# Corner values of a sampled attention: one tensor_reduce on VectorE and a copy on ScalarE in place of three additions on VectorE

### What is the reference?

```python
def one(im, x0, x1, y0, y1, wx0, wx1, wy0, wy1):
    def g(yi, xi):
        valid = ((yi >= 0) & (yi < Hi) & (xi >= 0) & (xi < Wi)).astype(im.dtype)
        v = im[:, jnp.clip(yi, 0, Hi - 1), jnp.clip(xi, 0, Wi - 1)]
        return v * valid[None]
    return g(y0, x0) * (wy0 * wx0)[None] + g(y0, x1) * (wy0 * wx1)[None] + g(y1, x0) * (wy1 * wx0)[None] + g(y1, x1) * (wy1 * wx1)[None]
...
k_sel = _grid_sample_zeros(k, grid)
v_sel = _grid_sample_zeros(v, grid)
...
kw, vw = (to_win(k_sel), to_win(v_sel))          # windows of 8 x 8, 4 heads of 16 channels
dots = jnp.einsum('wnqd,wnkd->wnqk', q, kw) * SCALE
dots = dots + bias.transpose(2, 0, 1)[None]
attn = jax.nn.softmax(dots, axis=-1)
out = jnp.einsum('wnqk,wnkd->wnqd', attn, vw)
out = jnp.einsum('bchw,oc->bohw', to_image(out), proj_w) + proj_b[None, :, None, None]
```

### Which lines change?

Before, VectorE added corners 2 and 3 onto corners 0 and 1 inside `M` (128 x 512) and then wrote the sum of the two remaining corners into the diagonal blocks of `vals` by two additions (64 x 256 each). After, one tensor_reduce on VectorE sums the four corners, read with the corner as the innermost index, into a new tile `vsum` (128 x 256, two buffers). ScalarE copies the halves of `vsum` into the diagonal blocks of `vals` in the next round, between the masked keys (`KM`) and the exponentials; TensorE then waits for this copy.

```diff
+        self.vsum = [m.sb(f"vsum{i}", [P, GATHERS * HD]) for i in range(2)]
...
@@ scalar
             pace.upto(n + .125)
+            if w < NGROUP:
+                act.wait_ge(self.kv_ready, w + 1)
+                if w >= VS:
+                    act.wait_ge(self.o_ready, w - VS + 1)
+                for p2 in range(2):
+                    r = slice(p2 * Q, (p2 + 1) * Q)
+                    last = act.activation(self.vals[w % VS][r, p2, :, 0:HD], self.vsum[w % 2][r, :].rearrange("p (n d) -> p n d", d=HD), ACT.Copy)
+                last.then_inc(self.vals_ready, 1)
             if 0 <= u < NGROUP:
                 act.wait_ge(self.s_ready, u + 1)
...
@@ tensor
                 pe.wait_ge(self.pt_ready, v + 1)
-                pe.wait_ge(self.kv_ready, v + 1)
+                pe.wait_ge(self.vals_ready, v + 1)
...
@@ vector
         def values(w):
             dve.wait_ge(self.samples_used, w + 1)
-            dve.tensor_tensor(M[:, 0:2, 1, :, :], M[:, 0:2, 1, :, :], M[:, 2:4, 1, :, :], ALU.add).then_inc(self.summed, 1)
-            dve.wait_ge(self.summed, w + 1)
-            if w >= VS:
-                dve.wait_ge(self.o_ready, w - VS + 1)
-            for p2 in range(2):
-                r = slice(p2 * Q, (p2 + 1) * Q)
-                last = dve.tensor_tensor(self.vals[w % VS][r, p2, :, 0:HD], M[r, 0, 1, :, :], M[r, 1, 1, :, :], ALU.add)
-            last.then_inc(self.kv_ready, 1)
+            if w > 1:
+                dve.wait_ge(self.vals_ready, w - 1)
+            dve.tensor_reduce(self.vsum[w % 2][:, :], M[:, :, 1, :, :].rearrange("p a n d -> p (n d) a"), AX.X, ALU.add).then_inc(self.kv_ready, 1)
```

More of the change, by code:

```diff
@@ L1240, in __init__ @@
         self.idx_loaded = [m.sem(f"idx_loaded{u}") for u in range(IS)]
-        (self.samples_used, self.summed, self.kv_ready, self.q_ready, self.qm_ready, self.ktps_ready, self.km_ready, self.dots_ready, self.dots_used,
+        (self.samples_used, self.kv_ready, self.vals_ready, self.q_ready, self.qm_ready, self.ktps_ready, self.km_ready, self.dots_ready, self.dots_used,
          self.s_ready, self.e_ready, self.ptps_ready, self.pt_ready, self.o_ready, self.rec_ready, self.att_ready, self.atps_ready,
          self.at_ready, self.y_ready, self.y_used, self.x1_ready, self.wqs_ready, self.qb_summed, self.qb_ready, self.weights_ready) = (m.sem(n) for n in (
-             "samples_used", "summed", "kv_ready", "q_ready", "qm_ready", "ktps_ready", "km_ready", "dots_ready", "dots_used",
+             "samples_used", "kv_ready", "vals_ready", "q_ready", "qm_ready", "ktps_ready", "km_ready", "dots_ready", "dots_used",
              "s_ready", "e_ready", "ptps_ready", "pt_ready", "o_ready", "rec_ready", "att_ready", "atps_ready",
```

### What did one profiled run look like?

The page is one execution under the profiler, slowest core; times in us unless marked ns, Lnnn a source line. Parts: engine busy times, 40 slices in busy tenths (PEclk is TensorE's granted clock), DMA queues, the critical chain, the costliest instruction groups (busy, mean ns, idle before and its releaser), DMA issues. The chain is left out here.

```text
span 23239.2 us, 319503 instructions
## 1 busy us (share of the span) xinstructions
PE 17733.5 (76%) x109200; PEld 14638.0 (63%) x109200; DVE 14766.8 (64%) x24747; ACT 11261.4 (48%) x29174; POOL 16047.7 (69%) x16420
## 2 busy tenths in 40 slices
PE   3556557798777977788777987779777887659888
PEld 2445445687566765677656874667656776548767
DVE  5655567665785568665776557855777656555552
ACT  1435545554555545555455544555455555544441
POOL 1777777777677767777677777777677776777500
PEclk7778778899888988899888998899888998779997
DMA  7337454777648764686648676487656875336666
GB/s 208 86 99 202 123 126 129 216 219 213 160 133 241 218 185 133 178 247 207 183 130 227 207 210 161 135 249 215 176 146 181 239 210 157 113 93 197 195 210 188
DMA packets 3006549, 4150.91 MB, mean 179 GB/s; under 512 B 553328, under 2 KB 2516848, under 8 KB 2869744
## 3 DMA queue, kind: packets, MB, share of 16 engines
q1 hardware_dynamic: 2472624, 3053.45, 45.6%
q0 software_dynamic: 524288, 1074.79, 16.4%
q10 hardware_dynamic: 8000, 2.06, 0.1%
HBM read 2707.29 MB, written 1421.34 MB: 178 GB/s over the span
## 5 line engine op out<-in xcount | busy, mean ns | idle before, releaser
L1295 POOL DMA_INDIRECT at_G<-table,at_idxg x16384 | 15949.2, 973 | 5596.2 <-issue 4963.8
L1361 ACT ACTIVATE at_E<-at_S,at_mx 128x64 f32<-128x64 f32 x16384 | 4089.1, 346 | 356.4 <-DVE at_mx L1491 355.2
L1462 DVE TENSOR_TENSOR at_M<-at_G,kc_attention 128x2048 f32<-128x2048 f32 x1024 | 2339.5, 2285 | 1479.2 <-DMA at_G<-table,at_idxg 1120.2
L1398 PE MATMUL kc_attention<-kc_ident,at_E 128*128 128x128 f32 x8192 | 1388.5, 326 | 1846.5 <-DVE at_x L1514 1602.5
L1398 PEld LDWEIGHTS kc_attention<-kc_ident,at_E 128*128 128x128 f32 x8192 | 1170.8, 170 | 2110.1 <-issue 1651.1
L1342 ACT ACTIVATE at_PT<-kc_attention 128x1024 f32<-128x1024 f32 x1024 | 1047.5, 1023 | 2877.5 <-PE kc_attention L1398 2844.8
L1497 DVE RECIPROCAL at_rec<-kc_attention 64x16 f32<-64x16 f32 x2048 | 519.8, 254 | 2992.4 <-PE kc_attention L1416 2938.3
L1406 PE MATMUL kc_attention<-kc_ident,at_M 128*128 128x128 f32 x16384 | 2365.4, 307 | 22.2 <-DVE at_M L1462 13.9
L1430 PE MATMUL kc_attention<-at_KM,at_Qm 128*128 128x256 f32 x8192 | 2342.1, 438 | 26.5 <-ACT at_KM L1348 26.5
L1406 PEld LDWEIGHTS kc_attention<-kc_ident,at_M 128*128 128x128 f32 x16384 | 2302.8, 225 | 31.1 <-ACT at_Qm L1324 31.1
L1416 PE MATMUL kc_attention<-at_vals,at_PT 128*128 128x68 f32 x16384 | 2069.5, 281 | 231.3 <-DVE at_S L1485 175.5
(11 more groups left out here) (238 smaller groups left out, 28881.0 us busy)
## 6 DMA issues: line engine op xcount, KB each, us to landing
table<-tb_T SPq DMA_DIRECT2D x1984, 256.0 KB
pl_mt<-pool_matrices SPq DMA_DIRECT2D x512, 596.0 KB
at_G<-table,at_idxg POOLq DMA_INDIRECT x16384
cv_xr<-x_padded SPq DMA_DIRECT2D x256, 640.0 KB
st_x<-in_x SPq DMA_DIRECT2D x256, 512.0 KB, 7.6
tb_x<-in_x SPq DMA_DIRECT2D x256, 512.0 KB, 7.0
at_x<-in_x SPq DMA_DIRECT2D x256, 512.0 KB
x_padded<-at_x SPq DMA_DIRECT2D x256, 512.0 KB, 6.1
```

Of the source, the lines that this page charges most:

```text
L1295: pool.indirect_dma_start(self.G[n % GB][:, i, :, :].rearrange("p a c -> p (a c)"), None, entries, bass.IndirectOffsetOnAxis(ap=self.idxg[ ...
L1361: last = act.activation(self.E[:, p, h, p2, :], self.S[:, p, h, p2, :], ACT.Exp, bias=self.mx[:, i:i + 1])
L1398: mm = pe.transpose(self.pt_ps[:, p, h * P:(h + 1) * P], self.E[:, p, h, :, :].rearrange("p a k -> p (a k)"), ident[:, :])
L1462: dve.tensor_tensor(M[:, :, :, :, :].rearrange("p a s n d -> p n a s d"), self.G[w % GB][:, :, :, :].rearrange("p n a (s d) -> p n a s d", ...
```

### How fast was the old version?

| what | value |
|---|---|
| time, median of 3 runs | 23147.91 us (23144.64 to 23151.78) |
| profiled execution, its own time | 23241.0 us |
| its span in the trace | 23239.2 us |
| mean granted TensorE clock | 0.869 |
| TensorE busy | 17733.5 us (76%) |
| VectorE busy | 14766.8 us (64%) |
| ScalarE busy | 11261.4 us (48%) |
| GpSimd busy | 16047.7 us (69%) |

### Did it help?

Change in run time: -0.35%.

The changed kernel takes 23083.36 us (median of 14 runs, 23056.41 to 23142.71), beside 23145.81 us for the kernel before (14 runs): a ratio of 0.9965, interval 0.9954 to 0.9977. It is faster by 62 us in the medians (which by themselves give 0.9973, inside that interval), where 248 us were forecast.

What follows compares the result with a forecast made beforehand. GpSimd was taken to bound the kernel wherever attention rounds run (gathers and their gaps, 20,913 us); 75% of 328 us of holding, 245 us, comes off, giving 22,900 us, range 22,760 to 23,090.

Steps and rivals of the forecast that it cites:

- the mechanism: GpSimd gathers started inside a VectorE operation reading two SBUF operands are held until it ends; a tensor_reduce holds none.
- the price of the holding: VectorE's three additions per round cost GpSimd's gathers L²/2.56 each: 0.18 and twice 0.07 us, 328 us over 1024 rounds.
- three quarters would arrive: Of 328 us saved in GpSimd's gathers, 75%, 245 us, shortens the kernel, since consumers set some rounds.
- a lighter VectorE: The new reduce on VectorE takes about 1.22 us, leaving VectorE 0.3 us per round lighter, without holding GpSimd.
- the copies: ScalarE's two added copies take about 0.75 us per round, covered by its 0.96 us mean wait; TensorE does not wait.
- The other side: Copies delay exponentials and output path in consumer-bound rounds, a net 0.2 us per round: 23,350 us; slower given 0.08.

### Why was the prediction right in direction and four times too large?

**The main cause.** The gain comes from gathers that VectorE no longer holds. GpSimd's 16,384 gathers fell from 15949.2 to 15799.0 us, by 150 us, and GpSimd's wait for gather buffers rose by 104 us (316.4 to 420.6 us). In one trace of each kernel only the first and the last image's attention became shorter, by 40.9 and 24.3 us; the middle six took 16187.66 us before and 16188.30 us after, though their gathers lost 82.5 us. Measured: 23083.36 us against 23145.81 us, 62 us less, with a ratio of 0.9965 (0.9954 to 0.9977), where 22,900 us were forecast. The direction was right for the reason given. That the time lies 7 us inside the stated range, 22,760 to 23,090 us, is owed to the width of the range and not to the working.

**Right: the mechanism.** The prediction said that a gather started inside a VectorE operation of two SBUF operands waits for that operation's end, and that a tensor_reduce does not hold it. With one more VectorE operation per round the changed kernel took 23330.7 us when that operation read two SBUF operands and 23241.6 us when it was of the same length and read one; the gathers differed by 151 us. Of 1580 gathers that were 0.12 us old during the new reduce, 17 were stretched (over 0.965 us, where an unhindered one takes 0.944 us), by 7.8 us in all. The Trainium skill, page "SBUF — State Buffer", section "Who interferes with whom", states that a VectorE instruction with two SBUF inputs contends with a GpSimd instruction that reads SBUF, and that tensor_reduce on trn2 never contends; the trace agrees. The same section infers that tensor_tensor leaves descriptor generation alone; here 458 of the 576 indirect gathers that met the 128x512 addition in this way, and which read their indices from SBUF, were stretched, and the measurement decides.

**Wrong: the price of the holding.** With a gather every 1.28 us that meets an operation of length L at random, the price was put at L²/2.56 per operation, with L the whole duration, 328 us in all. The traced excess was 145.1 us for the 128x512 addition (190 by the formula) and 37.9 us for the two 64x256 additions (141 by the formula), together 183 us. A held gather lost the time left of the operation less 0.125 us, and one that started in its last 0.125 us lost nothing. With L less 0.125 us the formula gives 126 and 71 us, 197 us in all: taking the whole duration makes 131 of the 145 us between 328 and 183. The forecast's own example shows it: the gather at 11006.07 us started 0.36 us before the end of the additions (11006.43 us) and lost 0.25 us, so that its extra time did not reach to that end. The 64x256 additions fell short of 71 us because starts were not at random: 81 of 297 gathers with time left started in their first 0.045 us and were not held. Another 24 us or so went to other VectorE operations, which held more after the change.

**Wrong: that three quarters would arrive.** The forecast let 245 of its 328 us arrive; in the traces 65 of 150 us did. It read the small wait of GpSimd (632 us of real waits, of which 316.0 us is a single wait for an index load) as a sign that GpSimd sets nearly every round. It does in the first image, which carries little other work: 40.9 us less in gathers made it 40.9 us shorter. In the middle six, with convolution, DCT, pooling and filters in the same rounds, GpSimd can run ahead by four buffers at most, and gathers that end sooner fill them sooner: the wait rose by 102.4 us there and the length stayed. With the holding alone gone (the additions replaced by one-operand operations of the same sizes, no copies) the middle six lost 97 us in gathers and became 40 us shorter, while GpSimd's wait rose by 61 us. So even the pure effect arrives there at about 40%, in one trace. What sets the middle rounds is not shown beyond this: VectorE has a part, as one more one-operand operation of 0.69 us per round made the middle six 106 us longer, 52 us of it in gathers.

**Wrong: a lighter VectorE.** The reduce was priced at 1.22 us by another reduce of 1024 elements, which reads contiguous ones. This one reads the four corners 2 KB apart and took 1917 ns, so that VectorE became 0.38 us per round heavier, not 0.3 us lighter (1963.2 us against 703.4 + 865.2 us for the three additions). With neighbouring elements the same reduce took 1219 ns. The Trainium skill, page "SBUF — State Buffer", section "Door 1: The DMA port swizzle", says that accesses which cross to a new 16-byte line each time pay a penalty; the two durations agree with that in direction. The time hardly felt it: 23064.29 us with the contiguous reduce, 19 us less than the changed kernel, inside the interval.

**Nearly right: the copies.** They took 0.83 us per round, where 0.75 us was forecast, and were said to be hidden. Without them the kernel took 23081.84 us, 1.5 us less than with them, and TensorE's wait for `AT`, the copy of the attention output, had risen only from 72.7 to 197.5 us with them. One trace shows the middle six images 43 us shorter without the copies; the timed runs (interval of 0.13% either way, 30 us) neither show nor exclude it. What is left open is how the last 40 us or so of the middle images divide between the reduce and the copies: the change gained 0 there, the holding alone 40 us, and the kernel with the contiguous reduce and no copies 29 us.

**The other side.** The strongest way to a slower kernel, copies that delay consumer-bound rounds by a net 0.2 us, did not come about as a whole: TensorE waited 125 us more for `AT`, and the middle images kept their length, but some of the 40 us that the holding alone gained there may have gone this way.

### What carries over to other kernels?

A small wait on an engine that runs ahead through a few buffers does not show that it sets the time: cut the span by stage and ask in each whether a shorter instruction shortens the stage or lengthens the wait. An operation on VectorE with two SBUF operands costs GpSimd's gathers something that VectorE's own rows don't show; count the stretched gathers in the trace, where the hold was 0.125 us shorter than what was left of the operation, rather than working the price out from the whole duration. A reduce is priced by one with the same stride, not by one with the same number of elements.

### What did the runs show of the hardware?

The last 1.1 to 1.2 ms, the later layers of the last image, is the same program in each kernel and yet took different times: from the last gather to the end, the traces of the eight kernels took 1195 to 1297 us, a spread about as wide as that of the changed kernel's timed runs (86 us). The windows view of its last part, all engines' busy time, then the granted clock; before, after, and with the one-operand operation added:
```profile
22820.00:23230.00 410.00, 343.67 (x1636) 305.92 (x1637) 119.44 (x174) 63.68 (x102) 0.00 (x0) 0.64 0.58 179
```
```profile
22755.00:23130.00 375.00, 308.46 (x1627) 269.04 (x1627) 118.46 (x172) 65.10 (x104) 0.00 (x0) 0.71 0.63 197
```
```profile
22890.00:23210.00 320.00, 252.74 (x1642) 210.00 (x1641) 118.43 (x172) 67.14 (x107) 0.00 (x0) 0.86 0.76 236
```
About 1640 matmuls took 410, 375 and 320 us at a granted clock of 0.64, 0.71 and 0.86. In these stretches the clock lay at 1.2 GHz for 293.5, 218.5 and 92.2 us and at 2.4 GHz for the rest, after a stretch of 400 us at 0.95 in which TensorE was busy for about nine tenths of the time (365.29 us before the change). This gave 33 of the 98 us by which the profiled execution after is shorter than the one before, in stages that the change does not touch: in a comparison of single traces, the stretches that the change touches are compared, and the whole time is left to the timed runs.

Most gathers that were held ended 0.82 us after the end of the VectorE operation (half of them between 0.815 and 0.821 us before the change; 0.70 us in the median for one tensor_tensor, of the corner weights). That speaks for a hold at one point early in a gather rather than a slowing of the whole; no run tried this by itself.

Two SBUF operands are not the only case. Before the change, 96 of the 112 gathers that were 0.12 us old during the 128x512 tensor_scalar of the convolution's input (`cv_t`, L522), which reads one SBUF operand, were stretched, by 19.1 us in all; of the 564 during the one-operand operation added to the changed kernel, a bn_stats, none was. The kind of the operation counts, and not the number of operands alone.
